# x loads of the rows stages split at partition 110, two of them under way, in a two-layer mixing kernel

### What is the reference?

```python
def layer(x, w, qw1, qw2, kw1, kw2, qdd, kdd):      # x: M T S
    ret = einsum('MTS,MN->NTS', x, w + eye(16))
    ret += einsum('ITS,TIM->MTS', einsum('MTS,TIM->ITS', x, qw1), qw2)
    ret += einsum('ITS,SIM->MTS', einsum('MTS,SIM->ITS', x, kw1), kw2)
    return ret + x * qdd[t] + x * kdd[s]
# out = layer(layer(x, layer-0 weights), layer-1 weights)
```

### What does the change do?

In the rows stages each x load is two DMAs, one for partitions 0 to 109 and one for partitions 110 to 127, both counted on the chunk's semaphore; the waits count 16 for each part. The load of chunk n there waits for chunk n - 2 and not for chunk n - 1. The x loads of tile 0 and those of the columns stages stay whole.

```diff
@@ -35,6 +35,8 @@
 CHUNKS = PAIRS // CHUNK_PAIRS
 CHUNK_GROUPS = GROUPS // CHUNKS
 SHARED_PAIRS = 28
+FREE_CHUNKS = CHUNKS - SHARED_PAIRS // CHUNK_PAIRS
+MOST_ROWS = 110
 BANKS = 7
 TABLE_BANK = BANKS - 1
 LENDING = 24
@@ -242,6 +244,18 @@
         def base_of(tile):
 
             return (tile % 2) * (PAIRS - SHARED_PAIRS)
+
+        def columns_order(tile):
+            return list(range(CHUNKS - 1, -1, -1) if tile % 2 else range(CHUNKS))
+
+        def x_parts(tile, c):
+
+            if tile and c in columns_order(tile)[:FREE_CHUNKS]:
+                return slice(0, MOST_ROWS), slice(MOST_ROWS, P)
+            return (slice(0, P),)
+
+        def x_there(tile, c):
+            return x_loaded[tile % 2][c], sum(16 * len(x_parts(t, c)) for t in range(tile % 2, tile + 1, 2))
 
         def region(tile, ph):
 
@@ -373,7 +387,7 @@
             def load_x(tile, c, behind=None):
 
                 if behind is not None:
-                    sp.wait_ge(x_loaded[tile % 2][behind], tile // 2 * 16 + 16)
+                    sp.wait_ge(*x_there(tile, behind))
                 if tile:
                     shift = (base_of(tile) - base_of(tile - 1)) // CHUNK_PAIRS
                     if 0 <= c + shift < CHUNKS:
@@ -383,8 +397,9 @@
                 if tile == 1 and c >= CHUNKS - EARLY_CHUNKS:
                     sp.wait_ge(built["dve"], len(items["dve"]))
                 first = base_of(tile) + c * CHUNK_PAIRS
-                sp.dma_start(outer[:, first:first + CHUNK_PAIRS, :, :].rearrange("p a t w -> p a (t w)"),
-                             strips(x, tile, c)).then_inc(x_loaded[tile % 2][c], 16)
+                there = outer[:, first:first + CHUNK_PAIRS, :, :].rearrange("p a t w -> p a (t w)")
+                for rows in x_parts(tile, c):
+                    sp.dma_start(there[rows], strips(x, tile, c)[rows]).then_inc(x_loaded[tile % 2][c], 16)
 
             def store(tile, c):
                 first = base_of(tile) + c * CHUNK_PAIRS
@@ -431,13 +446,10 @@
             load_x(0, 15)
             load_factors(sp, "pool", 6)
 
-            def columns_order(tile):
-                return range(CHUNKS - 1, -1, -1) if tile % 2 else range(CHUNKS)
-
-            free = CHUNKS - SHARED_PAIRS // CHUNK_PAIRS
+            free = FREE_CHUNKS
             own_items = len(items["pool"]) - STEPS * LAYERS
             for tile in range(len(TILES)):
-                coming = list(columns_order(tile + 1))
+                coming = columns_order(tile + 1)
                 if tile < LAST:
                     for n in range(free):
                         if tile == 0:
@@ -446,7 +458,7 @@
                             load_factors(sp, "pool", own_items + 3 + n)
                         if tile == 2 and own_items + 3 + free + n < len(items["pool"]):
                             load_factors(sp, "pool", own_items + 3 + free + n)
-                        load_x(tile + 1, coming[n], coming[n - 1] if n else None)
+                        load_x(tile + 1, coming[n], coming[n - 2] if n > 1 else None)
                     if tile == 0:
                         for i in range(7 + free, own_items + 3):
                             load_factors(sp, "pool", i)
@@ -614,7 +626,7 @@
                     if before_in_bank[group]:
                         need(*evac_wait(before_in_bank[group]))
                     if ph == "k0" and block_of(*group) % CHUNK_GROUPS == (CHUNK_GROUPS - 1) * backwards(tile, ph):
-                        pe.wait_ge(x_loaded[tile % 2][block_of(*group) // CHUNK_GROUPS], tile // 2 * 16 + 16)
+                        pe.wait_ge(*x_there(tile, block_of(*group) // CHUNK_GROUPS))
                     if ph == "q1":
                         need(*evac_wait((tile, "q0", n)))
                 for j in range(UNITS):
```

### What does the profiler show before the change?

One profiled execution on the slowest core, in us unless ns is written; L12 is line 12 of the kernel. 1 busy time (PEld: TensorE's weight loads), 2 busy tenths in 40 slices (PEclk: granted clock), 3 DMA queues, 4 the chain that ended last, 5 costly groups with the idle time before them and its releaser, 6 DMA issues.

```text
span 391.3 us, 18694 instructions; the slowest of 8 cores (379.2 to 391.3 us)
## 1 busy us (share of the span) xinstructions
PE 332.6 (85%) x8504; PEld 318.2 (81%) x8504; DVE 259.5 (66%) x349; ACT 224.3 (57%) x466; POOL 125.8 (32%) x144
## 2 busy tenths in 40 slices
PE   8888998789868797799976697899996889999993
PEld 7788897788768686688876696788886879999993
DVE  4597388765745687774746486774776579865763
ACT  1344568767735567777746456746776436564430
POOL 0367488780000076666300006831000124510000
PEclk9999999999988999999989899899999899999999
DMA  5999977653999775555899786543589970004898
GB/s 138 291 285 310 279 193 173 170 148 102 258 282 308 209 176 168 168 171 170 222 334 305 231 207 179 167 159 113 130 256 309 344 212 3 3 5 113 252 257 243
DMA packets 77806, 78.65 MB, mean 201 GB/s; under 512 B 8096, under 2 KB 73632, under 8 KB 77728
## 3 DMA queue, kind: packets, MB, share of 16 engines
q1 hardware_dynamic: 77728, 77.46, 69.6%
HBM read 43.89 MB, written 33.55 MB: 198 GB/s over the span
## 4 chain that ended last, share of the span: by engine, by line
PE 60%; issue 12%; ACT 8%; POOL 6%; DMA 5%; SPq 5%; DVE 2%; POOLq 0%; DVEq 0%
PE prod L631 54%; ACT ring_swap L535 6%; PE prod L582 4%; SPq L386 3%; DMA pool_factors<-q_factors 3%; POOL pool_factors L325 2%; DMA pool_factors<-k_factors 1%; PE own_table L582 1%; POOL pool_factors L327 1%; SPq L353 1%; POOL q_table L341 1%; POOL pool_factors L329 1%; DMA outer<-k_factors 1%; ACT inner L548 1%; ACT outer L548 1%
## 5 line engine op out<-in xcount | busy, mean ns | idle before, releaser
L631 PE MATMUL prod<-outer,ring_own 64*64 64x128 f32 x4096 | 270.7, 281 | 22.5 <-issue 17.5
L631 PE MATMUL prod<-inner,ring_swap 64*64 64x128 f32 x4096 | 268.2, 281 | 21.2 <-issue 21.2
L631 PEld LDWEIGHTS prod<-outer,ring_own 64*64 64x64 f32 x4096 | 259.3, 187 | 31.7 <-issue 25.8
L631 PEld LDWEIGHTS prod<-inner,ring_swap 64*64 64x64 f32 x4096 | 257.4, 187 | 22.6 <-issue 21.7
L519 DVE TENSOR_TENSOR outer<-prod,outer 128x512 f32<-128x512 f32 x128 | 87.1, 689 | 74.8 <-PE prod L631 74.7
L548 ACT ACTIVATE inner<-prod 128x512 f32<-128x512 f32 x128 | 76.9, 603 | 82.2 <-PE prod L631 82.2
L548 ACT ACTIVATE outer<-prod 128x512 f32<-128x512 f32 x128 | 75.4, 596 | 57.3 <-PE prod L631 57.2
L519 DVE TENSOR_TENSOR inner<-prod,inner 128x512 f32<-128x512 f32 x128 | 85.1, 687 | 32.4 <-PE prod L631 31.3
L325 POOL TENSOR_TENSOR pool_factors<-pool_factors 128x512 f32<-128x512 f32 x31 | 33.5, 1082 | 91.2 <-DMA pool_factors<-q_factors 87.6
L535 ACT ACTIVATE ring_swap<-prod,same_e 128x256 f32<-128x256 f32 x128 | 53.1, 482 | 14.4 <-PE prod L631 14.4
L488 DVE TENSOR_TENSOR ring_own<-own_table,same_e 128x1024 f32<-128x1024 f32 x32 | 38.9, 1216 | 9.9 <-PE prod L631 8.3
(11 more groups left out here) (25 smaller groups left out, 33.6 us busy)
## 6 DMA issues: line engine op xcount, KB each, us to landing
outer<-x_tiles SPq DMA_DIRECT2D x64, 512.0 KB, 6.7
out_tiles<-outer SPq DMA_DIRECT2D x128, 256.0 KB, 4.9
pool_factors<-q_factors SPq DMA_DIRECT2D x28, 280.0 KB, 5.7
outer<-q_factors SPq DMA_DIRECT2D x4, 280.0 KB, 10.9
pool_factors<-k_factors SPq DMA_DIRECT2D x6, 140.0 KB, 5.7
outer<-k_factors SPq DMA_DIRECT2D x2, 140.0 KB, 4.3
base_sb<-base SPq DMA_DIRECT2D x2, 8.0 KB, 2.5
```

What stands on the lines that cost most here:

```text
L631: last = pe.matmul(prod[there * HALF:(there + 1) * HALF, bank(*group), j, :], ring[stream][rows, at % RINGS, :, :, one - first_matrix(tile ...
```

### What were the times without the change?

| what | value |
| --- | --- |
| time, median of 3 runs | 392.48 us (390.85 to 396.35) |
| profiled execution: time / span of its slowest core | 393.05 us / 391.3 us |
| spans of the 8 cores | 379.2 to 391.3 us |
| PE busy | 332.6 us (85%) |
| DVE / ACT / POOL busy | 259.5 / 224.3 / 125.8 us |
| DMA queue q1 (all data) | 69.6% of 16 engines' span, 77.46 MB |
| granted TensorE clock, mean | 0.972 |

### What did the forecast say?

TensorE was taken to bound the kernel. From 392.5 us, 10 us of its 15.8 us of issue waits in the rows stages beside x came off, nothing in the columns stages, giving about 383 us, range 375 to 396.

### What happened to the run time?

Change in run time: +2.6%.

The changed kernel takes 401.38 us (median of 4 runs, 400.75 to 405.56), against 392.32 us before on the same chip: a ratio of 1.0258 with a 95% interval of 1.0205 to 1.0311. It is slower by 9.1 us.

The account below looks back on a forecast made before the run.

Parts of the forecast that it names:

- the idle "issue" time beside x loads is waiting for instruction blocks that queue with x: In three rows stages beside x loads, TensorE's 4.2, 7.8 and 3.8 us of issue waits are instruction fetches queued behind x.
- the 15.8 us that I took off: TensorE's issue waits in three rows stages; most would go if its instruction ring lay on a freed engine; 10 us subtracted.
- freeing engines of x would take most of these waits away: In the rows stages beside x, moving x off some engines removes most of 15.8 us of issue waits, counted as 10.
- the condition that TensorE's blocks come over a freed engine: TensorE's instruction ring lies on an engine the change frees of x; only then does most of 15.8 us go.
- two loads under way matter only as overlap: In the rows stages, the change lets two x loads overlap; no cost was counted for this in the 383 us.
- the main case: TensorE's instruction ring lies on an engine freed of x in the rows stages; 10 us saved, giving about 383 us.
- The clock: Fewer stalls may spare a clock dip such as the 0.94 in the third stage, worth under 2 us.
- The case against: TensorE's ring lies on an engine keeping x, with 1.6 times the bytes; issue waits grow a third, about 397 us.
- ten engines with x: In the changed rows stages ten engines carry x at 175 GB/s against 107 GB/s needed, so x is not late.

### Why was the prediction wrong?

I forecast 383 us, a gain of about 10 us; the change costs 9.1 us (392.32 to 401.38). The main cause is that TensorE's instruction blocks, 16 KB each and 67 in the kernel, start later: in the three rows stages that run beside x loads TensorE waited 10.7 us a core for them before and 19.6 us after. Both halves of the change do this. The second x load under way does more of it wherever the runs part the two; the cut at partition 110 adds to the delay where it was taken to remove it.

- **That the idle "issue" time beside x loads is waiting for instruction blocks that queue with x: right.** In all ten traces each such wait of over 0.5 us, bar those for a table, begins at the same place of a group of 256 instructions, and TensorE resumes 1.3 to 1.5 us (1.2 to 1.7 at the extremes of the changed kernel) after the end of a 16 KB block of queue q8; the transfer of a block takes about 1 us whether it is late or not. The Trainium skill, "Runtime: NRT & Kernel Launch", section "Instruction fetch mechanics", says that the sequencer refills instructions in 16 KiB blocks over a DMA queue of its own; the trace agrees, with 67 packets of 16,384 bytes for the 17,263 TensorE records of a core. It also calls that cost mostly hidden; here it is not, with 10.7 us of such waits a core before the change and 19.6 us after it. The size was read too high: the 15.8 us that I took off came from one core, the slowest, over windows that reached into the columns stages; the mean of the whole rows stages was 11.2 us.

- **That freeing engines of x would take most of these waits away: this step failed for the cut at 110.** It rested on the condition that TensorE's blocks come over a freed engine, and I gave that the larger chance without a row that located them. With nine extra x loads in the one rows stage that has none, TensorE's issue waits there are 0.7 us with whole loads and 2.6 us with loads cut at partition 110, one under way; with two under way 3.9 and 5.6 us. That is what one would see if the blocks of that stage come over engines that keep x under this cut and carry more of it. With a cut at partition 123 the stage takes 36.8 us, against 35.9 without extra loads, and no block waits over 2.75 us on the mean: those blocks are clear of the few engines that this cut loads. A cut at 119 and 126 in the kernel itself, two loads under way, did take waits away: 12.2 us for blocks in the three stages, where whole loads with two under way have 21.1 us on the same chip. Its time, 403.3 us against 401.1 for the kernel before, gained nothing, as TensorE waited 7.1 us for tables of GpSimd instead.

- **That two loads under way matter only as overlap: this step failed, and it is probably the larger part of the outcome.** I gave the second load no cost in the main case. Whole loads with two under way, and nothing else changed, take 407.8 us against 401.1 on the same chip (ratio 1.0193, 1.0092 to 1.0294), with 21.5 us of issue waits in the three rows stages, as the changed kernel's 20.2. The cut with one load under way takes 404.4 us (ratio 1.0109, 1.0012 to 1.0206), with some 4 us more of waits for late tables in it. In the stage with extra loads the second load adds 3.0 to 3.2 us of issue waits and the cut 1.7 to 1.9. The order of the two is likely and not certain, since the intervals overlap. There was nothing for the overlap to give: no wait of TensorE in the rows or columns stages before names an x load.

- **Why the waits grow as they do.** Counted from a mark near the moment at which it is asked for, a block in the quiet stage waits 2.0 to 2.5 us to start, and a wait of over about 2 us already shows as idle time (an estimate from the pace of TensorE, the transfer and the 1.4 us behind it; the traces have 0.03 us of idle time a block under 2 us and 1.36 us over 5 us). So the quiet stage is just at the limit, and nearly all further delay is lost. One whole load under way moves the latest block of that stage from 2.45 to 2.6 us, two to 4.1 us. Before the change the mean waits in the three stages were already 2.6 to 3.5 us.

- **The clock: I allowed for a gain of under 2 us from fewer dips; there are more of them.** In the three rows stages the granted clock stood at its lower level, 1.2 GHz, for 2.1 us a core before and 10.7 us after (mean of 8 cores), in stretches of 3.4 or 6.8 us, each of which began in or just behind a stall of 1.8 us or more. At half speed this costs at most (10.7 - 2.1) / 2 = 4.3 us. TensorE's busy time in the three stages grew by 4.1 us with the same products. The sum of the growth is then 9.0 us of issue waits and 4.1 of slower products, less 1.7 us of waits for tables that went away: 11.4 us.

- **The case against, that the blocks' engine keeps x and the waits grow by a third, for 397 us: right in kind, too small.** The waits grew by four fifths (11.2 to 20.2 us): they measure only what is beyond the limit, so they grow faster than the delay itself. The clock was left out of that sum.

How many engines the cut uses was miscounted. The prediction takes ten engines with x, which leaves six without, and 1.6 times the bytes on each of the ten. The Trainium skill, "DMA: Bandwidth & Descriptors", section "Why a DMA increments its semaphore by 16 and not by 1", gives the number of engines as the largest number up to 16 that divides the slowest dimension of source and destination, and the lowest-numbered ones; by that rule partitions 0 to 109 go over 11 engines and 110 to 127 over 9 of the same, so five are without x and the most loaded carry 440 / 11 + 72 / 9 = 48 KB of a load in place of 32, 1.5 times as much (an estimate from that page). The traces fit these counts: a whole load raises its semaphore in 16 steps, one cut at 110 in 22, one cut at 123 in 10 and one cut at 119 and 126 in 19. Those are 11 + 9, 3 + 5 and 7 + 7 + 2 by the page's rule, with one step more for each part (that last is argued from the three sums).

What stays open is which engine brings which block. One fixed engine, among those that the cut at 110 loads and the cut at 119 leaves free, would fit the last rows stage and most of the run with cuts at 119 and 126, where the blocks of the rows stage of tile 0 wait little (1.6 us in all); no run shows it, and 6.2 us of waits in the rows stage of tile 1 of that run have no account. Nor is it known why two single blocks, one in each of the rows stages of tiles 1 and 2, cost 3.3 and 2.3 us in the changed kernel, where they cost at most 0.9 us with either half of the change alone. And the shares cannot be read off the stage with extra loads: three times its growth for both halves, 3 x (42.9 - 37.2) = 17 us, is more than the 11.4 us measured.

### What carries over to other kernels?

When the busiest engine shows "issue" waits, lay the instruction queue's packets beside them: if it resumes a fixed time after a packet's end, at the same place of every 256 instructions, the cost is in how long a block waits to start, and what is under way on the data queue is the lever. Where one of the waits does not fit that pattern, look at the sequencer's semaphores: one long "issue" wait here was for a table of another engine. Keep no more bytes under way than the data's own deadline asks for; a second load in front of data that was never late only makes the blocks later. Before confining a transfer to some engines, put the same transfers into a quiet stage of the kernel and look at the blocks' waits, since a cut may as well load the engine that it was to free.

### What did the runs show of the hardware that was not expected?

- An instruction block of 16,384 bytes takes about 1.0 to 1.2 us to transfer in every stage. The delay is ahead of the transfer, and TensorE goes on 1.3 to 1.5 us behind its end.
- All 1778 waits of over 0.5 us that TensorE spent on blocks, in ten traces, begin at the same place of a group of 256 instructions.
- Nine whole loads of 512 KB, one under way, at a DMA share of 0.46 and 141 GB/s over the stage (core 3), lengthen a rows stage of TensorE by only 0.9 us (35.9 to 36.8, six cores at full clock); two under way, at 0.53 and 153 GB/s, by 4.5 us (to 40.4, all cores). What is in front of a block counts for more than the mean share.
- Each dip of the granted clock in the rows stages, 5 before and 22 after over the 8 cores, began in or just behind a stall of TensorE of 1.8 to 4.7 us.
- The same kernel took 392.3 us on one chip, 393.4 us in another set of runs and 401.1 us on a third occasion, so times are only set against runs beside them.
- Loads that wait in the queue for an x load delay what stands behind them: with the cut and one load under way the factors came late, and TensorE waited 4.0 us a core for a table, 7.1 us on one core in a single wait.
